# One attention and mixture-of-experts layer: the projection moved behind the transposes of the probabilities in TensorE's step

## The chip, the cores and the metric

The kernel runs on one core of a Trainium2 chip. The metric is device time in microseconds. The kernel before took 641.48 us (median of three runs, 641.25 to 642.07).

## The reference

The input x has 1024 tokens of 256 features, float32. With xn = layernorm(x), the kernel computes x + attention(xn) + mixture(xn).

```python
qkv = xn @ W_pack                  # 16 query, 8 key and 8 value heads of 128
q, k = rope(q), rope(k)
k, v = causal_conv2(k, conv_k), causal_conv2(v, conv_v)     # two taps along the tokens
scores = q k^T / sqrt(128)         # causal, window of 128 tokens
attention = softmax(scores) v @ W_o
gates = top-4 of 8 of softmax(xn @ router_w), normalised
h1 = silu(xn @ w1[e]); h2 = silu(h1 @ w2[e])
mixture = sum over e of gates[:, e] * (h2 @ w3[e])           # every expert on every token
```

## The kernel before

All work is laid out by hand, per engine, in steps. A step is named (g, i): g is a key-value head (0 to 7, with two query heads), i one of 8 tiles of 128 tokens. There is a lead-in with g = -1 and a tail of four steps with g = 8. Every engine runs its own list of operations for each step; the lists are joined by semaphores alone, so on each engine the order is exactly that of the code.

float32 products are made of three passes with rounded operands: a value is split in a high half and a low half, and high x high, low x high, high x low are summed in PSUM. So each product needs its operand rounded (on ScalarE or VectorE) and the rest subtracted (on VectorE or GpSimd) before TensorE can take it.

What TensorE does in a step (`step`, line 667):

- `piece(pieces[0..3])`: up to four pieces of the experts' work, in a period of four steps. For i % 4 = 0 and 1 these are two units of the second layer (`hidden`, lines 623 to 625, 12 matmuls each), as pieces 0 and 2. For i % 4 = 2 they are four units of the first layer (6 matmuls each, called units 0 to 3 here). For i % 4 = 3 they are four output tiles (`output`, line 657).
- `scores` for the attention unit two steps ahead (lines 542 to 544). In steps i = 2 and 6, `values` transposes half of a head's values (line 553).
- `project` (line 529): six 512-column matmuls that make one of a head's eight parts (keys, two queries and values for each half of the tokens). All parts share one PSUM bank, `part_ps`, so a projection waits until the part before has been read.
- `attend` (line 581), the values product of the unit one step behind; it needs the rounded probabilities `pt_hi` and their rest `pt_lo`.
- `transpose_probs` (line 566) of the step's own unit.
- `project_out` (line 596), the output projection of the unit two steps behind.

A hidden unit's products go into one of two banks, by the parity of its number. ScalarE takes tanh from the bank (line 861), VectorE makes SiLU of it (line 1157, which reads the bank a last time), ScalarE rounds it (line 868), and VectorE (odd units, line 1166) or GpSimd (even units, line 1331) makes the low half. `hidden` waits for the SiLU of the unit two before (`silu_done`).

What follows a projection of step i, in step i + 1: ScalarE's `take` comes first in its step (lines 797 and 798: two half copies, swapped for the rotation; for a value part lines 790 and 792). Behind it stand the rounding of the last hidden unit (line 868), of the probabilities (line 840), of weights, and then tanh of the step's first unit. VectorE's step begins with `by_cos` (line 1093), the part times the cosine, which waits for the take; behind it `high_out` (line 1047), `add_out` (1059), `low_out` (1051), the low half of the last odd hidden unit (1166) and then SiLU of the step's first piece. GpSimd's step begins with `by_sin` (line 1299), then the low probabilities (line 1323). In steps i = 2 and 6 VectorE makes the low half of the values (line 1134) from the bank `pt_ps`, which `transpose_probs` of the same step overwrites.

`issued(g, i)` says which part a step projects: at i = 0 the last part of head g, at i = 1 to 7 the parts 0 to 6 of head g + 1. Steps 54 and later (counted 8 g + i) have other, fewer pieces (a table for the tail).

Of the kernel before, what the change touches and what calls it, by code (L numbers as in the profile page):

```python
# [76 lines left out]
def rope_no(g, p):  # L77

    return 6 * g + (p if p < 3 else p - 1)


def kv_no(g, p):

    return 4 * g + {0: 0, 3: 1, 4: 2, 7: 3}[p]


def is_number(v):
    return isinstance(v, int)


def wait(eng, sem, count):

    if not is_number(count) or count > 0:
        eng.wait_ge(sem, count)


def unit_exists(u):
    return not is_number(u) or 0 <= u < UNITS


def part_exists(g):
    return not is_number(g) or 0 <= g < KV_HEADS
# [6 lines left out]
def block_kernel(nc, x, w_pack, w_o, conv_k, conv_v, router_w, w1, w2, w3, cos_t, sin_t, window, mask, sides, ident_c, before_c, out):  # L109
# [9 lines left out]
    with ExitStack() as ctx:  # L119
# [230 lines left out]
        def lead_in(g):  # L350
            return is_number(g) and g < 0
# [33 lines left out]
        def slot_cols(slot):  # L385
            return slice(slot * P, (slot + 1) * P)
# [92 lines left out]
        def _(pe):  # L479
# [31 lines left out]
            def project(g, p):  # L511

                slot, half = PARTS[p]
                pe.wait_ge(walo_done, 4 * g + slot + 1)
                if p:
                    pe.wait_ge(xlo_done, KC * (half + 1))

                before_g, before_p = (g, p - 1) if p >= 1 else (g - 1, NPARTS - 1)
                if part_exists(before_g):
                    if PARTS[before_p][0] == V_SLOT:  # L520
                        wait(pe, tap_done, kv_no(before_g, before_p) + 1)
                    else:
                        wait(pe, rot_done, rope_no(before_g, before_p) + 1)
                toks = slice(half * HALF, (half + 1) * HALF)
                terms = [(a, b, k) for k in range(KC) for a, b in ((wa_hi, xn_hi), (wa_hi, xn_lo), (wa_lo, xn_hi))]
                for n, (a, b, k) in enumerate(terms):
                    if p == 0 and n % 3 == 0:
                        pe.wait_ge(xlo_done, k + 1)
                    last = nc.tensor.matmul(part_ps[:, :], a[:, k, slot_cols(slot)], b[:, k, toks],  # L529
                                            start=n == 0, stop=n == len(terms) - 1)  # L530
                last.then_inc(part_mm, 1)
# [24 lines left out]
            def transpose_probs(g, i, u):  # L556

                wait(pe, norm_done, u + 1)
                wait(pe, unfolded, u)
                if i == 2:  # L560
                    wait(pe, vlo_done, 2 * g + 2)
                if i == 6 and part_exists(g + 1):
                    wait(pe, vlo_done, 2 * g + 3)
                for h in range(GROUP):
                    cols = slice(h * P, (h + 1) * P)
                    last = nc.tensor.transpose(pt_ps[:, cols], st[:, i % 4, cols], ident[:, :])  # L566
                last.then_inc(pt_mm, 1)
# [32 lines left out]
            def hidden(unit):  # L600

                _, layer, e, half, c = unit
                wait(pe, silu_done, hidden_no(unit) - 1)
                if layer == 2 and c < 2:

                    wait(pe, y_done, TILES * e + TILES // 2 * (half - 1) + c + 2)
                if layer == 1:
                    pe.wait_ge(xlo_done, KC * (half + 1))
                    chunks, w_hi, w_lo = KC, w1_hi, w1_lo
                    x_hi, x_lo, toks = xn_hi, xn_lo, slice(half * HALF, (half + 1) * HALF)  # L610
                else:
                    chunks, w_hi, w_lo = IC, w2_hi, w2_lo
                    x_hi, x_lo, toks = h1_hi, h1_lo, slice(0, HALF)
                for k in range(chunks):
                    if layer == 2 and c == 0:
                        wait(pe, hlo_done[k % 2], pair_no(unit) - IC // 2 + k // 2 + 1)
                    if layer == 1 and c == 0 and half == 0:
                        wait(pe, w1lo_done, KC * e + k + 1)
                    if layer == 2 and c == 0 and half == 0:
                        wait(pe, w2lo_done, IC * e + k + 1)  # L620
                    cols = slice(c * P, (c + 1) * P)
                    o = h_ps[c % 2][:, :]
                    nc.tensor.matmul(o, w_hi[:, k, cols], x_hi[:, k, toks], start=k == 0, stop=False)  # L623
                    nc.tensor.matmul(o, w_hi[:, k, cols], x_lo[:, k, toks], start=False, stop=False)  # L624
                    last = nc.tensor.matmul(o, w_lo[:, k, cols], x_hi[:, k, toks], start=False, stop=k == chunks - 1)  # L625
                last.then_inc(h_mm, 1)

            def output(e, tile):

                t = tile % (TILES // 2)  # L630
                if t == 0:
                    if tile == 0:
                        wait(pe, w3lo_done, 2 * e + 2)

                    quarter_no = 2 * IC * e + IC * (tile * P // HALF)
                if t == 0:
                    wait(pe, shifted, 2)
                    wait(pe, y_done, TILES * e + tile)
                elif t == TILES // 2 - 1:
                    wait(pe, y_done, TILES * e + tile - 2)  # L640
                else:

                    first = 4 * IC * e + 2 * IC * (tile * P // HALF)
                    last_chunk = is_number(e) and e == EXPERTS - 1 and tile >= TILES // 2
                    wait(pe, silu_done, first + (2 if last_chunk else 3) * IC - 2 + t)
                toks = slice(t * P, (t + 1) * P)
                if t == 0:
                    terms = [(h2_hi, b, k) for k in range(IC) for b in (w3_hi, w3_lo)]
                    terms += [(h2_lo, w3_hi, k) for k in range(IC)]
                else:  # L650
                    terms = [(a, b, k) for k in range(IC) for a, b in ((h2_hi, w3_hi), (h2_hi, w3_lo), (h2_lo, w3_hi))]
                for n, (a, b, k) in enumerate(terms):
                    if t == 0 and n < 2 * IC and n % 2 == 0:
                        wait(pe, hhi_done, 2 * quarter_no + IC + k + 1)
                    if t == 0 and n >= 2 * IC:
                        wait(pe, hlo_done[k % 2], quarter_no + IC // 2 + k // 2 + 1)
                    last = nc.tensor.matmul(y_banks[t][:, 0:HIDDEN], a[:, k, toks], b[:, k, :],  # L657
                                            start=n == 0, stop=n == len(terms) - 1)
                last.then_inc(y_mm, 1)

            def piece(found):
                if found and found[0] == "h":
                    hidden(found)
                elif found:
                    output(*found[1:])

            def step(g, i):
                pieces = mixture(g, i)
                piece(pieces[0])
                g2, i2, u2 = unit_at(g, i, 2)  # L670
                if unit_exists(u2):
                    scores(g2, i2, u2)
                if i == 6 and part_exists(g + 1):
                    values(g + 1, 0, TILES * g + i)
                if i == 2 and part_exists(g):
                    values(g, 1, TILES * g + i)
                g0, i0, u0 = unit_at(g, i, 0)
                piece(pieces[1])
                if lead_in(g) and i == 3:
                    router()  # L680
                outputs = pieces[2] and pieces[2][0] == "y"
                if outputs:
                    piece(pieces[2])
                pg, p = issued(g, i)
                if part_exists(pg):
                    project(pg, p)
                if lead_in(g) and i == 2:
                    transpose_x(1)
                if lead_in(g) and i == 4:
                    transpose_logits()  # L690
                if not outputs:
                    piece(pieces[2])
                g1, i1, u1 = unit_at(g, i, -1)
                if unit_exists(u1):
                    attend(g1, i1, u1)
                if unit_exists(u0):
                    transpose_probs(g0, i0, u0)
                piece(pieces[3])
                g1, i1, u1 = unit_at(g, i, -2)
                if unit_exists(u1):  # L700
                    project_out(g1, i1, u1)
# [709 lines left out]
```

## Time and profile before

| | before |
|---|---|
| median of three runs | 641.48 us |
| profiled execution | 642.15 us |
| its span, first to last instruction | 640.1 us |
| mean granted TensorE clock | 0.994 of full |
| TensorE busy (matmuls) | 97% of the span |
| VectorE busy | 75% |
| GpSimd busy | 74% |
| ScalarE busy | 65% |
| DMA, 16 engines, mean | 43 GB/s |

How to read the rows: times are microseconds from the span's start. A line of the timeline gives start, duration, engine, line of the kernel, operation, what it writes from what it reads, shape and count, and in brackets the idle time of the engine before it and what ended that. PE is TensorE, DVE VectorE, ACT ScalarE, POOL GpSimd. Matmuls overlap: their durations are longer than the distance of their starts.

### The profile page before, as it was taken

Reading aid. Unit: us, or ns where it says so; the run is one execution under the profiler, and the core shown is the slowest. Engines: PE = TensorE matmul, PEld = TensorE weight load, DVE = VectorE, ACT = ScalarE, POOL = GpSimd, SP = SyncE. Lnnn points to the kernel's source line nnn. Section 1 sums busy time; section 2 is a strip of 40 time slices with the busy share of each in tenths; the row PEclk is TensorE's granted clock in tenths of the full one; section 3 lists DMA queues with packets and bytes.
Section 4 is the critical chain, followed back from the end, with each engine's and each line's share of the span. In section 5 each row is a group of like instructions: output and inputs, shape, how many; then the busy total and the mean of one; then the engine's idle time right before and its main releaser. Section 6 shows DMA issues by size and latency. Waiting matters only on the chain.

```text
span 640.1 us, 11224 instructions
## 1 busy us (share of the span) xinstructions
PE 623.1 (97%) x3704; PEld 548.5 (86%) x3704; DVE 481.1 (75%) x905; ACT 418.5 (65%) x954; POOL 475.6 (74%) x396
## 2 busy tenths in 40 slices
PE   7899999999999999999999999999999999998997
PEld 6577888898989889898898989889898988987896
DVE  6778587885887768786778758877687867878665
ACT  3766786666667666766767667676667666667550
POOL 3685869777897878868698678978788786976550
PEclk9899999999999999999999999999999999999999
DMA  7420111102021021100111020210202000000001
GB/s 264 139 93 7 44 39 68 34 1 66 18 67 34 20 64 48 53 2 34 51 67 33 1 67 17 67 33 2 67 23 76 18 2 18 1 0 2 1 26 42
DMA packets 23480, 27.31 MB, mean 43 GB/s; under 512 B 1920, under 2 KB 16768, under 8 KB 23424
## 3 DMA queue, kind: packets, MB, share of 16 engines
q1 hardware_dynamic: 22336, 25.82, 12.3%
q10 hardware_dynamic: 1088, 0.79, 0.4%
q8 instruction: 30, 0.49, 0.3%
q14 instruction: 26, 0.21, 0.1%
HBM read 25.55 MB, written 1.05 MB: 42 GB/s over the span
## 4 chain that ended last, share of the span: by engine, by line
PE 85%; DVE 6%; ACT 3%; issue 3%; DMA 1%; SPq 1%; POOL 0%; DVEq 0%; ACTq 0%
PE h_ps L623 13%; PE h_ps L625 12%; PE h_ps L624 12%; PE part_ps L529 12%; PE h_ps L657 7%; PE wo_ps L596 6%; PE o_ps L581 6%; PE y_ps L657 6%; PE s_ps L544 2%; PE s_ps L543 2%; PE s_ps L542 2%; PE pt_ps L566 2%; DMA conv<-in_L_attn_conv_v 1%; DVE unit_sb L1157 1%; PE pt_ps L553 1%
## 5 line engine op out<-in xcount | busy, mean ns | idle before, releaser
L1157 DVE SCALAR_TENSOR_TENSOR unit_sb<-unit_sb,h_ps 128x512 f32<-128x512 f32 x128 | 87.5, 684 | 93.3 <-ACT unit_sb L861 93.2
L868 ACT CAST h_hi<-unit_sb 128x512 fp32r<-128x512 f32 x128 | 79.7, 622 | 63.0 <-DVE unit_sb L1157 61.5
L1331 POOL TENSOR_TENSOR h_lo<-unit_sb,h_hi 128x512 fp32r<-128x512 f32 x64 | 87.1, 1360 | 44.6 <-ACT h_hi L868 44.6
L623 PE MATMUL h_ps<-h_hi,w_hi 128*128 128x512 f32 x256 | 100.9, 394 | 0.8 <-POOL w_lo L1275 0.8
L624 PE MATMUL h_ps<-h_lo,w_hi 128*128 128x512 f32 x256 | 100.1, 391 | 0.0
L625 PE MATMUL h_ps<-h_hi,w_lo 128*128 128x512 f32 x256 | 100.0, 391 | 0.0
L832 ACT ACTIVATE st<-st,low 128x128 f32<-128x128 f32 x128 | 50.4, 396 | 75.8 <-DVE low L1081 75.8
L1323 POOL TENSOR_TENSOR pt_lo<-pt,pt_hi 128x512 fp32r<-128x512 f32 (+1 forms) x62 | 79.4, 1280 | 24.6 <-ACT pt_hi L840 24.6
L1275 POOL TENSOR_TENSOR w_lo<-w_raw,w_hi 128x512 fp32r<-128x512 f32 x62 | 93.2, 1517 | 4.2 <-ACT w_hi L744 3.7
L861 ACT ACTIVATE unit_sb<-h_ps 128x512 f32<-128x512 f32 x128 | 76.1, 595 | 30.2 <-PE h_ps L625 28.8
L1299 POOL TENSOR_TENSOR rot_sin<-swapped,sin_sb 128x512 f32<-128x512 f32 x48 | 62.7, 1307 | 32.6 <-ACT swapped L798 30.8
L1166 DVE TENSOR_TENSOR h_lo<-unit_sb,h_hi 128x512 fp32r<-128x512 f32 x64 | 77.2, 1206 | 1.5 <-ACT h_hi L868 1.4
L1318 POOL TENSOR_TENSOR st<-st,recip 128x256 f32<-128x256 f32 x64 | 46.0, 718 | 35.0 <-DVE recip L1098 34.9
L840 ACT CAST pt_hi<-pt 128x512 fp32r<-128x512 f32 (+1 forms) x64 | 38.1, 595 | 30.7 <-DVE pt L1143 30.7
L623 PEld LDWEIGHTS h_ps<-h_hi,w_hi 128*128 128x128 f32 x256 | 48.1, 188 | 11.1 <-issue 1.5
L625 PEld LDWEIGHTS h_ps<-h_hi,w_lo 128*128 128x128 f32 x256 | 48.0, 188 | 10.8
L624 PEld LDWEIGHTS h_ps<-h_lo,w_hi 128*128 128x128 f32 x256 | 48.2, 188 | 9.2
L529 PE MATMUL part_ps<-xn_hi,wa_hi 128*128 128x512 f32 x128 | 51.7, 404 | 4.4 <-DVE rot L1093 4.4
L623 PE MATMUL h_ps<-xn_hi,w_hi 128*128 128x512 f32 x128 | 54.0, 422 | 1.4 <-DVE unit_sb L1157 1.1
L624 PE MATMUL h_ps<-xn_lo,w_hi 128*128 128x512 f32 x128 | 51.1, 400 | 0.0
L625 PE MATMUL h_ps<-xn_hi,w_lo 128*128 128x512 f32 x128 | 51.1, 400 | 0.0
L529 PE MATMUL part_ps<-xn_hi,wa_lo 128*128 128x512 f32 x128 | 51.0, 398 | 0.0
(149 smaller groups left out, 1851.6 us busy)
## 6 DMA issues: line engine op xcount, KB each, us to landing
w_raw<-in_L_ffn_w SPq DMA_DIRECT2D x16, 512.0 KB, 3.5
w_raw<-in_L_ffn_w SPq DMA_DIRECT2D x8, 1024.0 KB, 5.2
wo_raw<-in_L_attn_W_o SPq DMA_DIRECT2D x8, 256.0 KB, 2.6
wa_raw<-in_L_attn_W_pack SPq DMA_DIRECT2D x14, 128.0 KB, 2.6
wa_raw<-in_L_attn_W_pack SPq DMA_DIRECT2D x7, 256.0 KB, 2.7
out<-acc SPq DMA_DIRECT2D x8, 128.0 KB, 1.7
acc<-in_L_attn_hidden SPq DMA_DIRECT2D x3, 256.0 KB, 7.4
cos_sb<-in_cos SPq DMA_DIRECT2D x2, 256.0 KB, 9.4
```

The source lines that it names most:

```text
L529: last = nc.tensor.matmul(part_ps[:, :], a[:, k, slot_cols(slot)], b[:, k, toks], start=n == 0, stop=n == len(terms) - 1)
L623: nc.tensor.matmul(o, w_hi[:, k, cols], x_hi[:, k, toks], start=k == 0, stop=False)
L624: nc.tensor.matmul(o, w_hi[:, k, cols], x_lo[:, k, toks], start=False, stop=False)
L625: last = nc.tensor.matmul(o, w_lo[:, k, cols], x_hi[:, k, toks], start=False, stop=k == chunks - 1)
L657: last = nc.tensor.matmul(y_banks[t][:, 0:HIDDEN], a[:, k, toks], b[:, k, :], start=n == 0, stop=n == len(terms) - 1)
L861: nc.scalar.activation(unit_sb[:, c % 2, :], h_ps[c % 2][:, :], ACT.Tanh, scale=0.5 if layer == 1 else 0.25).then_inc(tanh_done, 1)
L868: nc.scalar.copy(halves_of(layer)[0][:, c, :], unit_sb[:, c % 2, :]).then_inc(hhi_done, 1)
L1157: nc.vector.scalar_tensor_tensor(unit_sb[:, c % 2, :], unit_sb[:, c % 2, :], 1.0, h_ps[c % 2][:, :], ALU.add, ALU.mult).then_inc(silu_done, 1)
L1166: nc.vector.tensor_tensor(lo[:, c, :], unit_sb[:, c % 2, :], hi[:, c, :].bitcast(F32), ALU.subtract).then_inc(hlo_done[1], 1)
L1275: nc.gpsimd.tensor_tensor(lo[:, a, b], raw[:, a, b], hi[:, a, b].bitcast(F32), ALU.subtract).then_inc(lo_ready, 1)
L1323: nc.gpsimd.tensor_tensor(pt_lo[:, cols], pt[:, cols], pt_hi[:, cols].bitcast(F32), ALU.subtract).then_inc(ptlo_done, 1)
L1331: nc.gpsimd.tensor_tensor(lo[:, c, :], unit_sb[:, c % 2, :], hi[:, c, :].bitcast(F32), ALU.subtract).then_inc(hlo_done[0], 1)
```

## The change

In every step outside the lead-in the call of `project` moves from its place behind the scores (and, where the step has output tiles, behind the third of them) to the place behind `transpose_probs`, in front of the fourth piece. The lead-in's order stays. The other engines' lists stay as they are.

```diff
                 if outputs:
                     piece(pieces[2])
                 pg, p = issued(g, i)
-                if part_exists(pg):
+                if part_exists(pg) and lead_in(g):
                     project(pg, p)
                 if lead_in(g) and i == 2:
                     transpose_x(1)
...
                     attend(g1, i1, u1)
                 if unit_exists(u0):
                     transpose_probs(g0, i0, u0)
+                if part_exists(pg) and not lead_in(g):
+                    project(pg, p)
                 piece(pieces[3])
                 g1, i1, u1 = unit_at(g, i, -2)
                 if unit_exists(u1):
```

So TensorE's order in a step becomes: for i % 4 = 0 and 1: unit, scores, unit, values product, transposes, projection, output projection. For i % 4 = 2: unit 0, scores, values' transposes, unit 1, unit 2, values product, transposes, projection, unit 3, output projection. For i % 4 = 3: tile, scores, two tiles, values product, transposes, projection, tile, output projection.

## Rows read from the trace of the kernel before

**Rows 1.** The page, part 1: busy us, share of span and instructions.
```profile
PE 623.1 (97%) x3704; PEld 548.5 (86%) x3704; DVE 481.1 (75%) x905; ACT 418.5 (65%) x954; POOL 475.6 (74%) x396
```

**Rows 2.** Waits of TensorE: who waited for whom, us in total, times, longest.
```profile
PE part_ps L529 <- DVE rot L1093: 4.4, 5, 2.1
```

**Rows 3.** Timeline, TensorE, a step i = 2 (155.4 to 167 us).
```profile
155.72 0.28 PE L581 MATMUL o_ps<-pt_hi,v_hi 128*128 128x256 f32 x1
...
157.00 0.39 PE L623 MATMUL h_ps<-xn_hi,w_hi 128*128 128x512 f32 x1
...
160.94 0.40 PE L529 MATMUL part_ps<-xn_hi,wa_hi 128*128 128x512 f32 x1
...
162.33 0.40 PE L623 MATMUL h_ps<-xn_hi,w_hi 128*128 128x512 f32 x1
...
164.43 0.38 PE L566 MATMUL pt_ps<-ident,st 128*128 128x128 f32 x2
...
166.04 0.28 PE L596 MATMUL wo_ps<-wo_hi,ot_hi 128*128 128x256 f32 x1
...
166.75 0.28 PE L657 MATMUL y_ps<-w_hi,h_hi 128*128 128x256 f32 x1
```

**Rows 4.** Timeline of the same stretch, the other engines.
```profile
155.92 0.60 ACT L861 ACTIVATE unit_sb<-h_ps 128x512 f32<-128x512 f32 x1 [1.32 <-PE h_ps L625]
...
156.54 0.59 ACT L797 COPY swapped<-part_ps 64x512 f32<-64x512 f32 x1
...
157.75 0.69 DVE L1093 TENSOR_TENSOR rot<-part_ps,cos_sb 128x512 f32<-128x512 f32 x1
...
159.06 1.29 POOL L1323 TENSOR_TENSOR pt_lo<-pt,pt_hi 128x512 fp32r<-128x512 f32 x1
...
159.35 1.55 DVE L1166 TENSOR_TENSOR h_lo<-unit_sb,h_hi 128x512 fp32r<-128x512 f32 x1
...
160.82 0.68 DVE L1157 SCALAR_TENSOR_TENSOR unit_sb<-unit_sb,h_ps 128x512 f32<-128x512 f32 x1
...
162.86 0.68 DVE L1134 TENSOR_TENSOR v_lo<-pt_ps,v_hi 128x512 fp32r<-128x512 f32 x1
```

**Rows 5.** Timeline, a step i = 6 (193 to 199.5 us).
```profile
194.04 0.58 ACT L797 COPY swapped<-part_ps 64x512 f32<-64x512 f32 x1
...
194.87 0.39 PE L623 MATMUL h_ps<-xn_hi,w_hi 128*128 128x512 f32 x1
...
198.32 0.67 DVE L1157 SCALAR_TENSOR_TENSOR unit_sb<-unit_sb,h_ps 128x512 f32<-128x512 f32 x1
```

**Rows 6.** Timeline, a wait of TensorE in the lead-in (48 to 56 us).
```profile
49.08 0.69 DVE L1157 SCALAR_TENSOR_TENSOR unit_sb<-unit_sb,h_ps 128x512 f32<-128x512 f32 x1
...
49.82 0.50 PE L623 MATMUL h_ps<-xn_hi,w_hi 128*128 128x512 f32 x1 [0.45 <-DVE unit_sb L1157]
...
50.15 0.39 PE L624 MATMUL h_ps<-xn_lo,w_hi 128*128 128x512 f32 x1
```

**Rows 7.** Timeline, TensorE, the first step i = 2 (80 to 86.5 us).
```profile
80.88 0.48 PE L623 MATMUL h_ps<-xn_hi,w_hi 128*128 128x512 f32 x1
...
84.90 0.40 PE L529 MATMUL part_ps<-xn_hi,wa_hi 128*128 128x512 f32 x1
```

**Rows 8.** Timeline, the projection's first matmul in two steps i = 4.
```profile
104.38 0.47 PE L529 MATMUL part_ps<-xn_hi,wa_hi 128*128 128x512 f32 x1 [0.21 <-DVE rot L1093]
...
179.74 0.48 PE L529 MATMUL part_ps<-xn_hi,wa_hi 128*128 128x512 f32 x1
```

**Rows 9.** Timeline, step 56 (588 to 595 us).
```profile
590.77 0.47 PE L529 MATMUL part_ps<-xn_hi,wa_hi 128*128 128x512 f32 x1 [2.09 <-DVE rot L1093]
...
591.19 0.42 DVE L1051 TENSOR_TENSOR ot_lo<-o_ps,ot_hi 128x256 fp32r<-128x256 f32 x1
```

**Rows 10.** Stretch of step 56: busy us by engine, granted clock, DMA.
```profile
592.50:595.00 2.50, 2.50 (x13) 2.40 (x12) 1.55 (x4) 1.20 (x5) 2.13 (x3) 0.50 0.00 0
```

**Rows 11.** Timeline, VectorE, a low half in a step i = 1.
```profile
149.20 0.68 DVE L1166 TENSOR_TENSOR h_lo<-unit_sb,h_hi 128x512 fp32r<-128x512 f32 x1
```

## The prediction

> **What bounds the kernel now.** I read the page's busy line first: TensorE is busy 97% of the span [rows 1]. A busy matmul row alone proves little, since matmuls overlap in the records, so the second view is the list of TensorE's waits, and the third its order of time. The waits are few: the projection's bank, the largest entry, is waited for five times and 4.4 us in all [rows 2], most of it in the lead-in and at the very end. In the order of time of a middle step [rows 3] the matmuls follow each other without a hole: the 512-column ones start 0.23 us apart (six of the projection from 160.94 to 162.33, 1.39 us). So from about 110 to 585 us TensorE's queue is the clock of the kernel. An operation moved inside that queue costs nothing by itself. It pays only where it removes one of the few waits, and costs only where some other instruction now reaches its semaphore before the semaphore is raised. The work of the prediction is to find both kinds of place.
>
> **What the change removes and adds.** No instruction is added or removed; the six matmuls of a projection (one part) stay 1.39 us. 57 of the 64 projections move: steps g = 0 to 6 with i = 0 to 7, and g = 7 with i = 0. SP's queue and the DMAs are not touched, and every other engine keeps its own order. Two things shift in time. Everything that stood between the old and the new place (the layer's third unit where there is one, the values product, the transposes) comes 1.39 us earlier; and the projection itself comes later, so that ScalarE's take of it, the first instruction of ScalarE's next step, and VectorE's and GpSimd's rotation behind that take can only start when it has ended. Queued behind the take on ScalarE are the rounding of the last hidden unit and of the probabilities; behind the product with the cosine on VectorE is the whole rest of its step.
>
> **The matmuls' neighbours: nothing.** The first matmul behind the transposes takes about 0.08 us longer; today it is the output projection or the step's last piece, afterwards the projection. The extra moves with the place.
>
> **Steps i = 2 and 6: a new wait.** Here the step's four pieces are the four layer-1 units, in two banks. Unit 2 writes the bank of unit 0 and waits for VectorE's SiLU of unit 0. Call B the start of unit 0: 157.00 in [rows 3]. The projection stood at 160.94, B + 3.94, and covered that wait: SiLU ended at 160.82 + 0.68 = 161.50 [rows 4], and unit 2 started only at 162.33. After the change unit 2 is due at B + 3.94, 0.56 us before today's SiLU ends.
>
> Does that SiLU move? Its chain goes back in [rows 4] to the take of the projection before: ScalarE's two copies from 156.54, VectorE's product with the cosine at 157.75, three short operations, the low half of the last hidden unit at 159.35, then SiLU. VectorE has no hole in it; from take to SiLU's end it is 161.50 - 156.54 = 4.96 us. In step i = 6 the same chain is 198.32 + 0.67 - 194.04 = 4.95 [rows 5]. So the take alone sets it. After the change the projection of step i = 1 ends where that step's output projection begins. That one lasts 166.75 - 166.04 = 0.71 us where no transpose stands before it [rows 3], so the projection ends issue at B - 0.71. A result reaches ScalarE 0.20 us after the next matmul starts (values product 155.72 [rows 3], tanh 155.92 [rows 4]). The take thus starts at B - 0.51: 156.49 instead of 156.54 in step 2, and 194.36 instead of 194.04 in step 6.
> - Step 2: SiLU ends at 161.45. TensorE starts 0.05 us after a SiLU (49.08 + 0.69 to 49.82 [rows 6]): 161.50 against 160.94 due, 0.56 us of wait.
> - Step 6: SiLU ends at 198.99 + 0.32 = 199.31, TensorE can start at 199.36, due 194.87 + 3.94 = 198.81: 0.55 us.
> - A matmul that starts after a wait is 0.11 us longer (0.50 instead of 0.39 [rows 6, 3]). So 0.66 us each.
>
> There are 14 such steps (g = 0 to 6, i = 2 and 6), and the offsets from B repeat in the other twelve within 0.02 us. The first, at 80.88, differs: no output projection exists yet in the step before it, so the moved projection ends at 80.88 itself, the take is at 81.08, SiLU ends 4.96 later at 86.04, TensorE at 86.09 against 84.90 due [rows 7]: 1.19 + 0.11 = 1.30 us. Sum: 13 x 0.66 + 1.30 = 9.9 us, all on TensorE's path, since nothing later in its queue has slack to give back.
>
> **Is anything later in the same step next?** The probabilities' transposes there wait for the low half of the values, which VectorE ends at 162.86 + 0.68 = 163.54 [rows 4]. They stood at 164.43 and come to 164.43 - 1.39 + 0.66 = 163.70 [rows 3]. The 0.66 us of wait just covers it, by 0.16 us less the 0.05 of the handover. At nothing, then, with a thin cover. The values product needs the low probabilities (159.06 + 1.29 = 160.35 [rows 4]); over 2 us of cover.
>
> **Steps i = 4: a small gain.** The projection waits there for the cosine product of its own step: 0.21 us and a restart of 0.08 in the first of them, a restart of 0.08 alone (0.48 instead of 0.40) in the six others [rows 8]. Afterwards it comes over 3 us later and finds the bank free: 0.29 + 6 x 0.08 = 0.8 us back.
>
> **The end: taken at nothing.** In step 56 the projection waits 2.09 us, until 590.77, and the values product stands behind it [rows 9]. After the change the values product stands first there, and it waits for VectorE's low half of the output before it, 591.19 + 0.42 = 591.61 [rows 9]. So most of the 2 us wait stays under another name. Between 592.5 and 595.0 TensorE is granted half of its clock [rows 10], the 1.2 GHz level, after that idle time. If it falls as before, one projection more runs at half rate (0.85 us lost); if not, some 0.8 us is won. I take 0 and keep both ends.
>
> **Two rules weighed.** The low half at 159.35 takes 1.55 us, while the same operation at 149.20, with nothing of GpSimd's beside it at that moment, takes 0.68 [rows 4, 11]: it runs beside GpSimd's low probabilities, which started at 159.06, 0.29 us ahead of it, and ends 0.55 us after them. The Trainium skill (SBUF — State Buffer, Who interferes with whom) says that a VectorE operation with two SBUF inputs and a GpSimd operation that reads SBUF block each other, and that whoever issues first wins. By that rule the order of the two decides, and the trace agrees with it here; it is the first rival below.
> The Trainium skill (TensorE: Matmul & The Clock Gate, What's actually happening) also holds that the full clock is kept by activity and lost when the engine idles. The half clock after the 2.09 us wait agrees; whether new waits bring it is the third rival.
>
> **The rivals.**
> 1. *No new wait (not slower).* If VectorE's low half in steps 2 and 6 gets in before GpSimd's low probabilities, it takes 0.68 instead of 1.55, SiLU ends 0.87 us earlier, and unit 2 finds its bank free: 161.45 - 0.87 = 160.58 against 160.94. This decides once VectorE arrives more than 0.29 us sooner relative to GpSimd. Then only the first step's 1.30 - 0.87 and the gain of 0.8 remain: about 641.1 median. Against it: both operations hang on the same take, so their distance (0.29 us in step 2) should not change. Chance 0.08.
> 2. *The values' low half becomes the bound.* If SBUF contention lengthens one operation between SiLU and the low half (0.85 us instead of 0.68 happens already), the cover of 0.1 us is gone and the transposes wait as well: 0.3 to 0.6 us more in 14 steps, 4 to 8 us, 655 to 659. Chance 0.08.
> 3. *The clock drops after each new wait.* After a wait of 0.45 us the second matmul already took its normal 0.39 us [rows 6], so a wait of 0.56 us should not do it; if it did, each would cost well over 1 us: over 665. Chance 0.02.
> 4. *The projection's late end helps.* The wait of step 56 closes and the new waits are absorbed in it or in VectorE's own slack: 638 to 640. For it only the 2.09 us speaks. Chance 0.04.
> The forecast keeps 0.78.
>
> **How the numbers follow.** 9.9 - 0.8 + 0 = 9.1 us. The profiled execution took 642.15 us (span 640.1 and 2.05 around it), 0.67 above the median of the three timed runs; 642.15 + 9.1 = 651.25, or 641.48 + 9.1 = 650.6 as a median. Bounds: without the restart charge 1.5 us less, with the projection ending 0.08 earlier (the extra of the transposes left with the output projection) 1.1 less, the end -0.8 to +0.85: 647.2 to 651.5 from the terms alone. To hold 8 in 10 the range goes into the second rival above and a little way below: 646 to 655.5. A measurement of this kernel tells about 0.2%, 1.3 us, from no change. Faster by more: rival 4, 0.04, and a little of rival 1: 0.05. Within: the rest of rival 1, 0.07. Slower: 0.88.
>
> **What would show it.** In the profile after, TensorE's waits should have a new line, a layer-1 unit (L623 of before) waiting for VectorE's SiLU, some 14 times, 0.55 us each and one near 1.2; the 37.87 us from the unit 0 at 157.00 [rows 3] to the one at 194.87 [rows 5] becomes about 38.45; the take in steps 2 and 6 starts 0.5 us before unit 0; the wait of the projection for the cosine product is gone in the steps i = 4; the granted clock stays full. The transposes waiting for the values' low half would show rival 2, an unblocked low half of 0.7 us rival 1. I am wrong if the SiLU of unit 0 does not hang on the take.

## The result and the profile after

The changed kernel takes 649.93 us (median of four runs, 649.4 to 650.03), the kernel before 641.37 beside it (also the median of four): a ratio of 1.0125, interval 1.0113 to 1.0137. The profiled execution's span is 648.1 us, 8.08 us longer. It is slower, by 8.6 us where 9.1 were forecast.

The page of the kernel after, its span and its part 1 (answers to [rows 1]):

```profile
span 648.1 us, 11224 instructions
...
PE 623.0 (96%) x3704; PEld 544.3 (84%) x3704; DVE 483.5 (75%) x905; ACT 418.2 (65%) x954; POOL 473.3 (73%) x396
```

TensorE does the same 623 us of work; the 8 us are idle time. Its waits in the kernel after (answers to [rows 2]; waited for, us in total, times, longest):

```profile
PE h_ps L623 <- DVE unit_sb L1159: 7.9, 18, 1.1
PE o_ps L581 <- DVE ot_lo L1053: 3.7, 4, 1.7
...
PE part_ps L529 <- DVE rot L1095: 1.5, 3, 0.9
```

(Lines behind 697 are two higher than before.) The first entry stood at 1.1 us and three times in the kernel before; 14 of its 18 now are unit 2 of the steps i = 2 and 6. The waits of the projection fell from 4.4 to 1.5 us, those of the values product for the low half of the output rose from 1.1 to 3.7.

A step i = 2 of the kernel after in order of time, all engines (answers to [rows 3, 4]; unit 0 starts at 157.51, the B of the prediction):

```profile
156.80 0.28 PE L596 MATMUL wo_ps<-wo_hi,ot_hi 128*128 128x256 f32 x1
...
157.00 0.58 ACT L799 COPY swapped<-part_ps 64x512 f32<-64x512 f32 x1 [1.37 <-PE part_ps L529]
...
157.51 0.39 PE L623 MATMUL h_ps<-xn_hi,w_hi 128*128 128x512 f32 x1
...
158.21 0.69 DVE L1095 TENSOR_TENSOR rot<-part_ps,cos_sb 128x512 f32<-128x512 f32 x1 [1.25 <-ACT swapped L800]
...
159.51 1.30 POOL L1325 TENSOR_TENSOR pt_lo<-pt,pt_hi 128x512 fp32r<-128x512 f32 x1
...
159.81 1.55 DVE L1168 TENSOR_TENSOR h_lo<-unit_sb,h_hi 128x512 fp32r<-128x512 f32 x1
...
161.28 0.68 DVE L1159 SCALAR_TENSOR_TENSOR unit_sb<-unit_sb,h_ps 128x512 f32<-128x512 f32 x1
...
162.01 0.50 PE L623 MATMUL h_ps<-xn_hi,w_hi 128*128 128x512 f32 x1 [0.42 <-DVE unit_sb L1159]
...
163.30 0.68 DVE L1136 TENSOR_TENSOR v_lo<-pt_ps,v_hi 128x512 fp32r<-128x512 f32 x1
...
164.22 0.38 PE L566 MATMUL pt_ps<-ident,st 128*128 128x128 f32 x2
```

The take starts 0.51 us ahead of B and ScalarE had idled 1.37 us for it; VectorE idled 1.25 us for the take. From the take to SiLU's end it is 161.96 - 157.00 = 4.96 us, as before. Unit 2, due at B + 3.94 = 161.45, starts at 162.01, 0.05 us after SiLU. The bracket says 0.42 and not 0.56, because it counts from the modelled end of the matmul before, which lies 0.14 us behind the point where unit 2 was due. The transposes follow the values product without a wait, 0.24 us after the low half of the values (163.98).

The first of the 14 is longer (answers to [rows 7]), timeline of TensorE:

```profile
85.49 0.50 PE L623 MATMUL h_ps<-xn_hi,w_hi 128*128 128x512 f32 x1 [1.12 <-DVE unit_sb L1159]
```

### The profile page after: what moved, and what is told of

It is laid out like the page before. It is cut to its first block, busy times and chain, and to the rows that moved or that the text cites. A ratio compares the mean times of both kernels' runs of the same rounds, so it can differ in the third digit from the quotient of the medians.

```text
span 648.1 us, 11224 instructions
## 1 busy us (share of the span) xinstructions
PE 623.0 (96%) x3704; PEld 544.3 (84%) x3704; DVE 483.5 (75%) x905; ACT 418.2 (65%) x954; POOL 473.3 (73%) x396
## 4 chain that ended last, share of the span: by engine, by line
PE 78%; DVE 9%; issue 6%; ACT 3%; DMA 1%; SPq 1%; POOL 0%; DVEq 0%; ACTq 0%
PE part_ps L529 13%; PE h_ps L623 11%; PE h_ps L624 11%; PE h_ps L625 11%; PE h_ps L657 7%; PE o_ps L581 7%; PE y_ps L657 6%; PE wo_ps L596 5%; DVE unit_sb L1159 2%; PE pt_ps L566 2%; PE s_ps L543 2%; PE s_ps L544 2%; PE s_ps L542 2%; ACT swapped L800 1%; DVE h_lo L1168 1%
## 5 line engine op out<-in xcount | busy, mean ns | idle before, releaser
L1325 POOL TENSOR_TENSOR pt_lo<-pt,pt_hi 128x512 fp32r<-128x512 f32 (+1 forms) x62 | 77.3, 1247 | 26.9 <-ACT pt_hi L842 26.9
L529 PE MATMUL part_ps<-xn_hi,wa_hi 128*128 128x512 f32 x128 | 55.6, 434 | 1.5 <-DVE rot L1095 1.5
L529 PE MATMUL part_ps<-xn_lo,wa_hi 128*128 128x512 f32 x128 | 50.4, 394 | 0.0
```

Of the source, the lines that this page charges most:

```text
L1325: nc.gpsimd.tensor_tensor(pt_lo[:, cols], pt[:, cols], pt_hi[:, cols].bitcast(F32), ALU.subtract).then_inc(ptlo_done, 1)
```

## Where the 8 us are

From unit 0 of the first step i = 2 (80.88 before, 80.29 after) to unit 0 of the last step i = 6 (571.35, 578.55) it was 490.47 us and is 498.26: 7.79 more. In it lie 13 of the waits. A step i = 2 or 6 took 9.75 us (157.00 to 166.75) and takes 10.43 (157.51 to the next step's 167.94), 0.68 more; in the first, unit 1 to values product took 4.25 us (82.75 to 87.00) instead of the usual 2.87, 1.38 more: 1.38 + 12 x 0.68 = 9.5. So 1.7 us came back in the same stretch. The fourteenth wait adds 0.67 behind that stretch; the steps 55 and 56 give back 0.58. Two shares are not the change's. What stands ahead of the first step i = 2 was 0.59 shorter in this execution, and 0.54 of that lies ahead of 46.67 us, in the lead-in, where nothing was moved. From the start of the last output projection to the end of the span 0.78 us more passed (4.64 instead of 3.86); the same stretch takes 4.74 us in the first experiment below, a faster kernel, and 3.89 in the changed kernel with a filler. The cause of this last difference is open. Sum: 7.79 + 0.67 - 0.58 - 0.59 + 0.78 = 8.07, and 0.01 in the tail.

## The experiments

The theory: in the steps i = 2 and 6 the projection covered unit 2's wait for SiLU of unit 0; nothing else costs. The rivals tested: the late end of every projection costs, wherever it stands; a second limit stands right behind the first; the wait only looks like SiLU's.

**The old place in the steps 2 and 6 only.**

```diff
-                if part_exists(pg) and lead_in(g):
+                if part_exists(pg) and (lead_in(g) or i % 4 == 2):
...
-                if part_exists(pg) and not lead_in(g):
+                if part_exists(pg) and not (lead_in(g) or i % 4 == 2):
```

> The changed kernel with the projection back at its old place in the 14 steps i = 2 and 6 only; it stays behind the transposes in the other 43. Theory (in those steps the projection was the cover of unit 2's wait for SiLU of unit 0; the late take alone costs nothing): SiLU ends about B + 4.45 and unit 2 is due at B + 5.33, so TensorE's line L623 <- SiLU falls back to the three lead-in waits of before, and the small gains stay (projection of steps i = 4, about 0.8 to 1.6 us): 640.0 to 641.0 us, ratio to before 0.997 to 1.000. Rival (the late end of every projection is what costs, wherever the step): the waits come back in other steps, 645 to 650 us.

640.29 us, ratio 0.9977 (0.9968 to 0.9985). Waits of TensorE in this kernel:

```profile
PE o_ps L581 <- DVE ot_lo L1053: 3.9, 4, 1.7
PE part_ps L529 <- DVE rot L1095: 2.0, 3, 0.9
...
PE h_ps L623 <- DVE unit_sb L1159: 1.3, 4, 0.5
```

The 14 waits are gone, and 43 of the 57 moved projections together gain: the stretch from the first step 2 to the last step 6 is 489.09 us, 1.38 less than before. This is the version that beats both kernels. The steps 55 and 56 give 0.37 more. The rival of the late end falls. Part of the lead over the kernel before hangs on TensorE's clock at the end (see the account of the end below): in the executions with a mean granted clock of 0.999 or more the medians are 640.08 us here (7 of 11) and 640.81 in the kernel before (6 of 40), 0.7 us apart instead of 1.3.

**Only the steps 2 and 6.**

```diff
-                if part_exists(pg) and lead_in(g):
+                if part_exists(pg) and (lead_in(g) or i % 4 != 2):
...
-                if part_exists(pg) and not lead_in(g):
+                if part_exists(pg) and not (lead_in(g) or i % 4 != 2):
```

> The opposite: only the 14 projections of steps i = 2 and 6 stand behind the transposes, the other 43 at their old place. Theory: the cover is gone although every take in front of it is as early as before. SiLU ends as in the kernel before, B + 4.50 in steps 2 and B + 4.12 in steps 6, unit 2 is due at B + 3.94: waits of 0.61 and 0.23 us, 0.11 more for each restart, 1.4 in the first: 6 x 0.72 + 7 x 0.34 + 1.4 = 8 us, 648.5 to 650 us, and the waits in steps 6 clearly shorter than in steps 2 (in the changed kernel they are equal). Rival (the late end of the projections costs): 641 to 643 us.

649.0 us, ratio 1.0114 (1.01 to 1.0128). Timeline of TensorE and VectorE in a step 2, then in a step 6 (unit 0 at 157.17 and 195.74):

```profile
161.01 0.67 DVE L1159 SCALAR_TENSOR_TENSOR unit_sb<-unit_sb,h_ps 128x512 f32<-128x512 f32 x1
...
161.74 0.51 PE L623 MATMUL h_ps<-xn_hi,w_hi 128*128 128x512 f32 x1 [0.47 <-DVE unit_sb L1159]
...
199.19 0.68 DVE L1159 SCALAR_TENSOR_TENSOR unit_sb<-unit_sb,h_ps 128x512 f32<-128x512 f32 x1
...
199.92 0.50 PE L623 MATMUL h_ps<-xn_hi,w_hi 128*128 128x512 f32 x1
```

In step 2 unit 2 starts at B + 4.57, 0.63 us late, in step 6 at B + 4.18, 0.24 us late (0.61 and 0.23 expected). So the loss of cover alone makes the wait. The late take of the full change makes the two kinds of step equal, at 0.56 us: more in steps 6, a little less in steps 2.

**SiLU in front of the low half.** In VectorE's steps i = 2 and 6 of the changed kernel:

```diff
+                late = not lead_in(g) and i % 4 == 2 and not alone(*step_before(g, i))
+                if late:
+                    piece(0)
                 if not alone(*step_before(g, i)):
                     for unit in deferred(g, i):
                         low_unit(unit)
-                piece(0)
+                if not late:
+                    piece(0)
```

> The changed kernel with SiLU of unit 0 put in front of the low half of the last hidden unit in VectorE's steps i = 2 and 6. Theory: SiLU then starts when tanh of unit 0 has ended (about B + 2.9) and unit 2 finds its bank free at B + 3.94; but the sum of VectorE's work up to the low half of the values is the same, it ends near B + 6.3, and the transposes are now due at B + 6.04 instead of 6.7. So the wait moves: TensorE's line L623 <- SiLU disappears and a line L566 <- low half of the values appears, 14 times, 0.3 to 0.5 us: 644 to 648 us. Rival (there is no second limit behind the first): 640 to 641 us.

662.07 us, ratio 1.0318 (1.0304 to 1.0332). The kind of wait is the expected one, its size is not: 1.1 us in steps 6 (0.5 in the last) and 1.7 in steps 2 (1.9 in the first), where 0.3 to 0.5 were expected. Waits of TensorE, and the timeline of VectorE in a step 2 (unit 0 at 159.22):

```profile
PE pt_ps L566 <- DVE v_lo L1136: 20.7, 15, 1.9
```

```profile
162.10 0.69 DVE L1159 SCALAR_TENSOR_TENSOR unit_sb<-unit_sb,h_ps 128x512 f32<-128x512 f32 x1 [0.50 <-ACT unit_sb L863]
162.70 1.61 DVE L1168 TENSOR_TENSOR h_lo<-unit_sb,h_hi 128x512 fp32r<-128x512 f32 x1
...
164.57 1.44 DVE L1114 TENSOR_TENSOR k_raw<-rot,rot_sin 128x512 f32<-128x512 f32 x1
...
166.26 0.67 DVE L1136 TENSOR_TENSOR v_lo<-pt_ps,v_hi 128x512 fp32r<-128x512 f32 x1
```

I had counted VectorE's work as a fixed sum. It is not: VectorE now idles 0.50 us for tanh in front of SiLU, the low half still takes 1.61 us beside GpSimd, and the sum of the rotated keys becomes 1.44 instead of 0.84 us. The low half of the values ends at B + 7.71 instead of B + 6.47. So the second limit is real, and in the changed kernel only a thin cover keeps it out; the 1.1 to 1.7 us are the price of this order of VectorE's work, which ends later, and not the size that the limit has in the changed kernel.

**The low half ahead of the take.** In ScalarE's and VectorE's steps i = 2 and 6 of the changed kernel (each operation leaves its old place):

```diff
+                if early and not alone(*step_before(g, i)):
+                    for unit in deferred(g, i):
+                        high_unit(unit)
                 if part_exists(pg):
                     take(pg, p)
...
+                if early:
+                    for unit in deferred(g, i):
+                        low_unit(unit)
                 if rotated:
                     by_cos(pg, p)
```

> The changed kernel with the rounding of the last second-layer unit put in front of ScalarE's take, and its low half in front of VectorE's cosine product, in steps i = 2 and 6; both engines idle there in the changed kernel while they wait for the projection. Theory: the low half runs in that hole, alone (0.7 instead of 1.55 us), the chain from take to SiLU loses about 1.5 us, SiLU ends before B + 3.1 and the low half of the values before B + 5.2: neither unit 2 nor the transposes wait. The change's small gains are then all that is left: 639.5 to 641 us, ratio 0.996 to 0.999, which would beat both kernels. Rival (the bound is elsewhere, the wait only looks like SiLU's): 648 to 650 us.

642.14 us, ratio 1.0006 (0.9997 to 1.0015), so no difference to before: 7.8 us better than the changed kernel, but about 1 us short of the expectation. Timeline of VectorE and TensorE in a step 2 (unit 0 at 156.84):

```profile
156.37 0.69 DVE L1172 TENSOR_TENSOR h_lo<-unit_sb,h_hi 128x512 fp32r<-128x512 f32 x1
...
159.23 0.69 DVE L1163 SCALAR_TENSOR_TENSOR unit_sb<-unit_sb,h_ps 128x512 f32<-128x512 f32 x1
...
160.17 1.80 DVE L1118 TENSOR_TENSOR k_raw<-rot,rot_sin 128x512 f32<-128x512 f32 x1
...
162.22 0.67 DVE L1140 TENSOR_TENSOR v_lo<-pt_ps,v_hi 128x512 fp32r<-128x512 f32 x1
...
163.04 0.41 PE L566 MATMUL pt_ps<-ident,st 128*128 128x128 f32 x2
```

The low half runs alone in 0.69 us, SiLU ends at B + 3.08, unit 2 waits no more. But now the sum of the rotated keys takes 1.80 us, and in steps 2 the transposes wait: 0.19 us here (due at 162.85), 0.70 in the first. From one step 2 to the next step 6 it is 37.96 to 38.08 us, in the version with the old place 37.76.

**The same reordering in the kernel before** (the diff above on the old order).

> The kernel before with the same reordering as the last version (rounding of the last second-layer unit in front of ScalarE's take, its low half in front of VectorE's cosine product, in steps i = 2 and 6). Theory: there SiLU of unit 0 had 0.8 us and more of cover, so nothing on TensorE's path changes: 641 to 642.3 us, ratio 0.999 to 1.001. It shows that the gain of that version against the changed kernel comes from the wait it removes, not from the reordering as such. Rival (the reordering is worth something by itself): under 639.5 us.

648.33 us, ratio 1.0108 (1.0089 to 1.0126): the expectation missed. Waits of TensorE, then the timeline of a step 2:

```profile
PE part_ps L529 <- DVE rot L1097: 4.7, 10, 2.1
PE pt_ps L566 <- DVE v_lo L1138: 2.2, 2, 1.5
```

```profile
157.94 0.59 ACT L797 COPY swapped<-part_ps 64x512 f32<-64x512 f32 x1
...
161.75 1.80 DVE L1116 TENSOR_TENSOR k_raw<-rot,rot_sin 128x512 f32<-128x512 f32 x1
...
164.62 0.41 PE L566 MATMUL pt_ps<-ident,st 128*128 128x128 f32 x2
...
165.13 0.50 PE L623 MATMUL h_ps<-xn_hi,w_hi 128*128 128x512 f32 x1
```

In the old order the last second-layer unit ends next to the step's end, so rounding it first pushes the take from B - 0.46 to B + 0.91, and VectorE's whole step with it: the transposes, unit 3 and the projection of step 4 wait (each step 2 behind the first becomes 0.56 us longer, the next step 4 by 0.33 to 0.40). So the hole used in the version above is made by the change itself: there the unit ends 1.39 us earlier and the take must wait anyway.

**A filler in front of SiLU**, in the steps 2 and 6, once in the changed kernel and once in the kernel before; it adds work that writes an unused tile:

```diff
+                if not lead_in(g) and i % 4 == 2 and not alone(g, i):
+                    nc.vector.memset(filler[:, 0:256], 0.0)
                 piece(0)
```

> The changed kernel with one more VectorE instruction, filling 256 columns of an unused tile with zeros, in front of SiLU of unit 0 in the 14 steps i = 2 and 6. Theory: SiLU of unit 0 is on TensorE's path there, so each of the 14 waits grows by the filler's own length d (0.2 to 0.35 us by VectorE's other 256-column operations): 14 d, 653 to 655.5 us. Rival (VectorE has slack there and the wait has another cause): within 0.7 us of the changed kernel, 649 to 650.7 us.

> The kernel before with the same filler in the same place. Theory: SiLU of unit 0 had at least 0.78 us of cover behind the projection (161.55 against 162.33) and the transposes 0.8 us, so a filler of 0.2 to 0.35 us disappears: 641 to 642.3 us, the first step i = 2 alone (cover 0.1 us) may show 0.2 us. Rival (VectorE bounds these steps in both kernels): 644 to 647 us.

In the changed kernel 652.56 us, ratio 1.0174 (1.0156 to 1.0192), 2.6 us above the 649.93 of the changed kernel. In the kernel before 642.65 us, ratio 1.0017 (1.0008 to 1.0027). Timeline of VectorE in the first:

```profile
161.74 0.27 DVE L1215 MEMSET filler<- 128x256 f32 x1
161.94 0.62 DVE L1160 SCALAR_TENSOR_TENSOR unit_sb<-unit_sb,h_ps 128x512 f32<-128x512 f32 x1
```

The filler delays the end of SiLU by 0.22 us (B + 4.67 instead of B + 4.45), and the period of eight steps grows from 76.52 us (38.08 and 38.44) to 76.95 (38.29 and 38.66), 0.21 to 0.22 per wait: TensorE pays the filler in full. In the kernel before it costs 0.07 us per period of eight steps, all of it in the step i = 4, where the projection waits for VectorE's cosine product: 0.44 us from the first step 2 to the last step 6, against 2.86 in the changed kernel. The whole is 0.35 us above the expected range, but the cover swallowed most of it. In the changed kernel the median lies 0.44 us under the range. Of the 14 x 0.22 = 3.1 us that the timelines show, the profiled spans show 2.3 (650.4 and 648.1), because the end of the span was 0.75 us longer in the changed kernel's profile.

**The low half left out.** Zeros in place of the last second-layer unit's low half, at the same point, in the steps 2 and 6 of the changed kernel:

```diff
+                    if zero:
+                        nc.vector.memset(lo[:, c, :].bitcast(F32), 0.0).then_inc(hlo_done[1], 1)
+                        return
```

> The changed kernel with the low half of the last second-layer unit left out in steps i = 2 and 6: zeros are written in its place (no input is read), at the same point of VectorE's order. Theory: the low half is long only because it meets GpSimd's low probabilities; an operation of the same size that reads nothing takes at most 0.7 instead of 1.55 us, SiLU of unit 0 ends near B + 3.6 and the wait L623 <- SiLU is gone. VectorE's next operation with two SBUF inputs, the sum of the rotated keys, then meets GpSimd's weights as it does in the version with the low half ahead, so the transposes may wait up to 0.2 us in steps 2: 640 to 643.5 us. Rival (the wait is set by tanh or by the take alone): 648 to 650 us.

641.61 us, ratio 0.9997 (0.9986 to 1.0008). Timeline of VectorE and GpSimd in a step 2:

```profile
158.41 1.29 POOL L1328 TENSOR_TENSOR pt_lo<-pt,pt_hi 128x512 fp32r<-128x512 f32 x1
158.84 0.48 DVE L1169 MEMSET h_lo<- 128x512 f32 x1
159.28 0.69 DVE L1159 SCALAR_TENSOR_TENSOR unit_sb<-unit_sb,h_ps 128x512 f32<-128x512 f32 x1
159.66 1.29 POOL L1280 TENSOR_TENSOR wo_lo<-wo_raw,wo_hi 128x512 fp32r<-128x512 f32 x1
...
160.23 1.27 DVE L1114 TENSOR_TENSOR k_raw<-rot,rot_sin 128x512 f32<-128x512 f32 x1
```

An operation that reads nothing passes GpSimd's low probabilities in 0.48 us, and the wait of unit 2 is gone. SiLU ends at B + 3.56 instead of B + 4.45. The next operation with two inputs in SBUF is held instead: it takes 1.27 us and ends 0.55 us after GpSimd's weights (160.95), and the transposes of steps 2 wait, so each of these steps behind the first is 0.16 to 0.29 us longer than in the kernel before. The Trainium skill (SBUF — State Buffer, Who interferes with whom) says that a VectorE operation with two SBUF inputs contends with a GpSimd operation that reads SBUF, and that the one that issues second is blocked. The trace agrees: GpSimd's weights start at 159.66, the held operation at 160.23. The low half takes 1.55 us in the meeting and 0.69 out of it (the version with the low half ahead), so some 0.9 us of each SiLU's delay are the meeting with GpSimd.

## Why the prediction was right, and where it was off

- *The new wait.* Right in place, cause and size. Forecast 0.66 us in 13 steps, measured 0.66 to 0.69; forecast 1.30 in the first, measured 1.38. It hangs on the take, the take on the projection's end, and the take stands at B - 0.51 in both kinds of step as forecast. The filler, the two partial changes and the zeroed low half each confirm it from another side.
- *The transposes' cover.* Forecast at nothing with a cover near 0.1 us; measured no wait, 0.24 us from the low half's end to the transposes' start. The handover is not the 0.05 us of a matmul: where the transposes do wait for that low half (SiLU in front, low half ahead, low half left out), they start 0.14 to 0.15 us after it. So the cover was about 0.1 us as forecast, but by luck: I had left the low half's end at B + 6.54 though SiLU moves, and it came at B + 6.47, which pays for the longer handover.
- *The gain.* "0.29 + 6 x 0.08 = 0.8 us back" was too small by half: 1.7 us came back, 1.38 in the version with the old place in steps 2 and 6. The first step i = 4 went from 9.72 us (100.56 to 110.28) to 9.26 (100.91 to 110.17), 0.46 instead of 0.29; the others by 0.05 to 0.09, 0.08 forecast. In the first step i = 2 unit 3 had waited before (0.42 us from the transposes' start, 88.43 to 88.85, instead of 0.13 at 164.43 to 164.56) and no longer does, 0.29 us that I had not seen. The remainder, some 0.5 us, is spread: from step 6 to the next step 2, with no step i = 4 between, it is 37.41 instead of 37.44 us in the version with the old place. I had put the neighbours of the moved matmuls at nothing; that term is about 0.01 us per step and I had left it out.
- *"The end: taken at nothing."* The wait came back under another name as forecast, but it grew from 2.09 us to 0.82 + 1.69, since I had looked at step 56 alone. Step 55 has only one output tile in front of the values product, so it waits too; both waits are for the low half of the output. Timeline of step 55 and 56 after, and the stretch of step 56 with the granted clock, the third number from the end (answers to [rows 9, 10]):

```profile
592.12 0.36 PE L581 MATMUL o_ps<-pt_hi,v_hi 128*128 128x256 f32 x1 [0.82 <-DVE ot_lo L1053]
...
599.02 0.42 DVE L1053 TENSOR_TENSOR ot_lo<-o_ps,ot_hi 128x256 fp32r<-128x256 f32 x1
...
599.58 0.36 PE L581 MATMUL o_ps<-pt_hi,v_hi 128*128 128x256 f32 x1 [1.69 <-DVE ot_lo L1053]
```

```profile
599.50:602.00 2.50, 2.42 (x15) 2.19 (x16) 2.07 (x3) 0.38 (x2) 2.50 (x2) 1.00 0.00 0
```

  The clock stayed at its full level (2.4 GHz) behind this 1.69 us wait, where it had been half behind the 2.09 us of before, and the two steps came out 0.58 us shorter (15.17 instead of 15.75 us from the scores of step 55 to those of step 57), inside the bounds given. Two opposite shares stand in this 0.58. The version with only the steps 2 and 6 moved keeps the order of before in the steps 55 and 56 and waits 2.06 us, but with the full clock behind it, and there the two steps take 14.18 us:

```profile
597.26 0.47 PE L529 MATMUL part_ps<-xn_hi,wa_hi 128*128 128x512 f32 x1 [2.06 <-DVE rot L1095]
```

```profile
597.50:600.00 2.50, 2.50 (x17) 2.23 (x17) 2.42 (x5) 0.59 (x2) 2.50 (x3) 1.00 0.00 0
```

  So the half clock had cost 1.57 us in the profile of before, and at the same clock the move makes the two steps 0.99 us longer. That the clock held is no accident of one profile: with the projection moved in step 56 the mean granted clock was 0.998 or more in 39 of 44 executions, with it at its old place in 9 of 58.
- *The rivals.* The low half did not get ahead of the low probabilities: 0.30 us between their starts (159.51 and 159.81), 0.29 before. The clock did not drop with the 14 waits: the mean granted clock is 0.998.
- *The sum.* 9.1 us forecast and 8.6 measured lie closer together than the terms: the 14 waits cost 0.3 us more than the 9.9 forecast, the gain was 0.9 larger, the end gave 0.6. That the sum came so close is in part luck.

## What to carry to other kernels

In a queue that never idles a move is free by itself; read which waits the moved block was covering, follow each back to the instruction that sets it, and put that end against the new due time, with the next wait behind it done in the same way. A block may be worth moving in most steps and dear in a few: here leaving it in place in 14 of 57 steps turned 1.25% slower into 0.23% faster.

## What was not expected of the hardware

- VectorE's queue is not a fixed sum of work. In the profile of the changed kernel 41 operations of 512 columns with two inputs in SBUF started while GpSimd had nothing running, and took 0.68 or 0.69 us; 77 started behind an operation of GpSimd's that was still running, took 0.71 to 1.78 us, and each ended 0.55 or 0.56 us after that operation. When one was moved out of a meeting the next one was held: 1.55 became 0.69 for the low half, and 0.84 became 1.80 for the sum of the rotated keys. So the version with the low half ahead stays behind the one with the old place (642.14 and 640.29 us), and about half of the 1.24 us by which the low half of the values comes later in steps 2 with SiLU in front is this.
- After waits of 1.69 to 1.72 us in step 56 TensorE kept the full clock in all six profiles that have them. After waits of 2.06 to 2.09 us it had half of it in three of four (the kernel before, and its two versions with the reordering and the filler) and all of it in the fourth, the version with only the steps 2 and 6, which fell to half behind a later wait of 1.83 us. So the length of one wait does not decide alone; what does was not tried.
